# Perceiver block on eight cores: the residual's first half added by an identity product on TensorE, and the first value's bias row multiplied earlier

## The edit

Four things. The matrix X[:, 0:256] is multiplied by the identity into the bank of the output product, so that this bank holds the new X; statistics and normalisation read the bank, and ACT copies it into X after the first normalisation. The bias row of the first value (`h0`) is multiplied, in every layer but the first, in the wait for the second half of the last probabilities, where the identity product stands too. The filler goes from 12 to 10 matmuls and writes another bank. And in the cross attention, the last of the 16 maxima is taken in two halves; the first turned scores wait for the first of them alone.

```diff
-WARM = 12
+WARM = 10
@@ largest(c, g), DVE, cross attention
             dve.wait_ge(part_done, n + 1)
-            nc.vector.tensor_reduce(partmax[:, g, :, c], score[:], AX.X, ALU.max).then_inc(partmax_ready, 1)
+            last = n + 1 == len(part_no)
+            for js in (slice(0, 2), slice(2, 4)) if last else (slice(0, 4),):
+                nc.vector.tensor_reduce(partmax[:, g, js, c], score[:, js], AX.X, ALU.max).then_inc(partmax_ready, 1)
             if c == NC - 1:
-                minus_largest(g, n)
+                minus_largest(g, n + last)
@@ turned_scores(n), PE, cross attention
+            if n < 2:
+                pe.wait_ge(partmax_ready, len(part_no) + n)
             if n == 0:
-                pe.wait_ge(partmax_ready, len(part_no))
@@ ACT, between attention and feed-forward
+            act.wait_ge(ln_normed.sem, ln_normed.at(l, 1))
+            nc.scalar.copy(X[:, 0:256], out_bank(l, 0)[:, 0:256]).then_inc(x_added.sem, 1)
@@ POOL, last layer
-                pool.wait_ge(ln_normed.sem, ln_normed.at(l, 1))
+                pool.wait_ge(x_added.sem, x_added.at(l, 2))
@@ DVE, norm
             dve.wait_ge(chunk_done.sem, chunk_done.at(l, unit_end["wo"]))
-            nc.vector.tensor_tensor(X[:, 0:256], out_bank(l, 0)[:, 0:256], X[:, 0:256], ALU.add).then_inc(x_added.sem, 1)
-            dve.wait_ge(x_added.sem, x_added.at(l, 2))
-            nc.vector.bn_stats(stats[:, 0:6], X[:, 0:256]).then_inc(stats_ready.sem, 1)
+            nc.vector.bn_stats(stats[:, 0:6], out_bank(l, 0)[:, 0:256]).then_inc(stats_ready.sem, 1)
...
-            for h, src in enumerate((X[:, 0:256], shift_bank)):
+            for h, src in enumerate((out_bank(l, 0)[:, 0:256], shift_bank)):
@@ DVE, end of a layer
             dve.wait_ge(half_done.sem, half_done.at(l, 2))
+            dve.wait_ge(x_added.sem, x_added.at(l, 2))
@@ PE, attention
+            def unit_bias(unit):
+
+                n = SPANS[int(unit[1])][1]
+                bias_row(out_of(unit)[:, 0:n], l, 2 * int(unit[1]) + (unit[0] == "h"), lambda rows: rows[:, 0:n])
+
+            def keep_rows():
+
+                nc.tensor.matmul(out_bank(l, 0)[:, 0:256], ident[:], X[:, 0:256], start=False, stop=False)
+
             def turn_probs(a):
                 for g in range(2):
+                    if (a, g) == (1, 1):
+                        keep_rows()
+                        if l:
+                            pe.wait_ge(v_ready.sem, v_ready.at(l, 2))
+                            unit_bias("h0")
                     dst = turn_bank(l, f"p{a}{'ab'[g]}")
@@ PE, behind the attention
-            keep_clock(out_of("h0"), WARM)
+            keep_clock(side_bank, WARM)
@@ ffn_in, PE
-                bias_row(out_of(unit)[:, 0:n], l, 2 * j + (name == "h"), lambda rows: rows[:, 0:n])
+                if unit != "h0" or l == 0:
+                    unit_bias(unit)
```

## What the kernel has to compute

```python
x = x + cross_attention(layernorm(x), ctx, ctx, ...)      # 16 heads, 2048 context rows
x = x + causal_attention(layernorm(x), ...)               # latent keys and values
# the third part is added to x:
for i in range(6):
    x = attn_layer(shift_tokens(x), Wqkv[i], q_scale[i], k_scale[i], Wo[i]) + x
    x = ffn_layer(shift_tokens(x), ln_g[i], ln_b[i], W1[i], b1[i], W2[i], b2[i]) + x

def shift_tokens(t):          # the second half of the columns moves down by one row
    a, s = split(t, 2, -1)
    return concatenate([a, pad(s, one row on top)[:-1]], -1)

def ffn_layer(x, g, bln, W1, b1, W2, b2):
    mu = x.mean(-1); var = ((x - mu) ** 2).mean(-1)
    xn = (x - mu) / sqrt(var + 1e-05) * g + bln
    a, gate = split(xn @ W1 + b1, 2, -1)
    return a * gelu(gate) @ W2 + b2
```

## Where the time went without the edit

| what | value |
|---|---|
| median of 3 runs | 611.28 us (606.04 to 611.62) |
| the profiled execution | 608.15 us, span 606.4 us |
| spans of cores 0 to 3 | 605.6, 606.0, 606.4, 605.1 us, granted clock 0.949 to 0.952 |
| spans of cores 4 to 7 | 587.5, 584.0, 590.6, 588.2 us, granted clock 0.990 to 1.000 |
| slowest core, busy | PE 583.0 us (96%), DVE 427.0 (70%), ACT 328.2 (54%), POOL 105.1 (17%) |
| DMA | 111.52 MB, mean 184 GB/s |
| L1652 filler matmuls, core 4 | 72 in six layers |

### Its profile

How to read it: one execution, slowest core, us unless ns; L and a number is a source line. 1 busy time by engine, 2 the same in 40 slices (tenths; PEclk the granted TensorE clock), 3 DMA queues, 4 the chain that set the end, 5 groups by cost and what they waited for, 6 DMA issues and landing times.

```text
span 606.4 us, 10083 instructions; the slowest of 8 cores (584.0 to 606.4 us)
## 1 busy us (share of the span) xinstructions
PE 583.0 (96%) x3877; PEld 445.6 (73%) x3877; DVE 427.0 (70%) x636; ACT 328.2 (54%) x615; POOL 105.1 (17%) x105
## 2 busy tenths in 40 slices
PE   8999989998989999999999999999999999999997
PEld 5766667884857768877688766987688776888766
DVE  4488876767756776588774978758785778759761
ACT  4333245665334757357743786527674587536731
POOL 2310000000006300081001800045000720007010
PEclk9999999998999998899988999899988999889999
DMA  7452036226118998994589845998369954995000
GB/s 210 105 133 70 1 96 183 73 71 183 53 44 235 296 314 267 299 289 127 195 268 316 258 149 196 283 308 257 141 212 315 272 176 145 289 331 181 5 0 10
DMA packets 65850, 111.52 MB, mean 184 GB/s; under 512 B 6202, under 2 KB 18094, under 8 KB 65804
## 3 DMA queue, kind: packets, MB, share of 16 engines
q1 hardware_dynamic: 65804, 110.88, 59.5%
HBM read 110.74 MB, written 0.13 MB: 183 GB/s over the span
## 4 chain that ended last, share of the span: by engine, by line
PE 62%; ACT 5%; DVE 1%; issue 1%; DVEq 0%
PE proj L1663 14%; PE proj L1692 10%; PE proj L1679 10%; PE proj L1693 10%; PE score L1663 5%; ACT prob L1307 4%; PE proj L1652 3%; PE turnb L1758 2%; PE score L1772 1%; PE turnb L1872 1%; PE proj L1704 1%; PE turnb L1794 1%; PE turnb L1781 1%; ACT ring_hi L1346 1%; PE turnb L1833 1%
## 5 line engine op out<-in xcount | busy, mean ns | idle before, releaser
L1539 DVE TENSOR_TENSOR ring_raw_as<-ring_raw,ring_hi 128x1024 fp32r<-128x1024 f32 (+1 forms) x64 | 69.1, 1129 | 1.7 <-ACT ring_hi L1329 1.7
L1413 POOL TENSOR_TENSOR turned_half<-straight,cur_tab 128x512 f32<-128x512 f32 x24 | 33.8, 1410 | 190.2 <-ACT straight L1288 185.6
L1692 PE MATMUL proj<-ring_hi,x_hi 128*128 128x512 f32 x144 | 60.9, 423 | 0.5 <-ACT x_hi L1279 0.5
L1329 ACT CAST ring_hi<-ring_raw 128x1024 fp32r<-128x1024 f32 (+1 forms) x64 | 59.1, 981 | 2.0 <-DMA ring_raw<-in_L_ffn_Wqkv_dram 2.0
L1679 PE MATMUL proj<-ring_hi,x_lo 128*128 128x512 f32 x144 | 56.4, 406 | 0.0
L1539 DVE TENSOR_TENSOR chunk_low<-chunk,ring_hi 128x1024 fp32r<-128x1024 f32 (+1 forms) x44 | 48.8, 1153 | 1.2 <-ACT ring_hi L1329 1.2
L1421 POOL TENSOR_TENSOR rnorm<-ss,minus_half 128x8 f32<-128x8 f32 x24 | 44.5, 1853 | 2.5
L1679 PE MATMUL proj<-ring_hi,normed_lo 128*128 128x512 f32 (+1 forms) x116 | 44.3, 382 | 0.0
L1692 PE MATMUL proj<-ring_hi,normed_hi 128*128 128x512 f32 (+1 forms) x116 | 44.2, 381 | 0.0
L1307 ACT ACTIVATE prob<-score,negmax,rnorm 128x128 f32<-128x128 f32 x96 | 42.4, 462 | 3.3 <-DVE negmax L1510 3.3
L563 DVE TENSOR_REDUCE partmax<-score_a 128x4 f32<-128x2048 f32 x16 | 36.7, 2291 | 8.4 <-PE score_a L783 8.4
(11 more groups left out here) (247 smaller groups left out, 1379.3 us busy)
## 6 DMA issues: line engine op xcount, KB each, us to landing
ring_raw<-in_L_ffn_Wqkv_dram SPq DMA_DIRECT2D x24, 1024.0 KB, 6.6
ring_raw<-in_L_ffn_W_dram SPq DMA_DIRECT2D x18, 1024.0 KB, 8.3
chunk<-in_L_ffn_W_dram SPq DMA_DIRECT2D x16, 1024.0 KB, 7.7
chunk<-in_L_ffn_Wqkv_dram SPq DMA_DIRECT2D x12, 1024.0 KB, 5.6
ring_raw<-in_L_ffn_Wo_dram SPq DMA_DIRECT2D x6, 1024.0 KB, 7.5
chunk<-in_L_ffn_Wo_dram SPq DMA_DIRECT2D x6, 1024.0 KB, 8.3
ring_raw<-in_L_ffn_W_dram SPq DMA_DIRECT2D x8, 684.0 KB, 6.4
chunk<-in_L_ffn_W_dram SPq DMA_DIRECT2D x4, 684.0 KB, 5.6
```

Source lines behind the costliest of these rows:

```text
L1329: nc.scalar.copy(high_slot(g)[at], raw[g % SLOTS][at]).then_inc(chunk_high.sem, 1)
L1413: nc.gpsimd.tensor_tensor(turned_half[:, r % 2].rearrange("p (h d) -> p h d", h=HALF), straight[:, r % 2].rearrange("p (h d) -> p h d", h= ...
L1539: nc.vector.tensor_tensor(low_part[g % SLOTS][at], raw[g % SLOTS][at], high_slot(g)[at].bitcast(F32), ALU.subtract).then_inc(chunk_low.sem, 1)
L1692: nc.tensor.matmul(dst, hi_lhs[:, t], hi[:, t, 0:n], start=first and t == 0, stop=False)
```

## Expected

PE was taken as the bound, busy almost throughout, with its queue and the chains it waits for deciding. 2.7 + 1.7 + 0.6 less 0.4 gives 4.6 us off 611.28: 606.7 us, range 601 to 611.

## Timing with the edit

Faster: a run takes 0.56% less time than it did.

| | median | spread | runs |
|---|---|---|---|
| kernel before, in this comparison | 604.32 us | 602.25 to 628.4 | 20 |
| changed kernel | 600.52 us | 598.07 to 603.04 | 20 |

The ratio is 0.9944, with a 95% interval of 0.9931 to 0.9957: the change saves 0.56%, about 3.4 us. It is taken from fast runs alone, those in which neither half of the chip ran over 1% longer than the other at a lower clock, and so it differs a little from the ratio of the two medians, 0.9937.

A forecast was written before the change was run, and what follows sets the result against it.

The forecast's parts named there:

- The norm: Output product to first transposes: the residual add leaves the chain, statistics start 0.46 us sooner; six layers give about 2.7 us.
- The fillers: PE's filler matmuls in the norm: two fewer take 0.43 us off PE, so PE follows the shorter chain.
- The wait for the probabilities: PE's 0.89 us idle should fit identity product and bias row, up to 0.1 us lost per layer; 0.4 us subtracted.
- The strongest way to the other side: In the wait for probabilities: the two added matmuls do not fit, PE pays 0.7 us more in each of six layers.
- The bias row: First value's bias row leaves a place where PE is full: 0.3 to 0.4 us in each of five layers, 1.7 us.
- The split maximum: Cross attention: first turned scores start up to 1.1 us sooner, PE waited 0.65 us there; gain about 0.6 us.

The follow-up runs named there:

- the norm's part alone: Kernel before plus identity product, statistics and normalisation from the bank, ACT's copy and 10 fillers; bias row and maximum unchanged; one full-clock run, 588.03 us, no ratio.

## Looking back

### Why the prediction had the places of the gain right, and its time and sizes wrong

The prediction said 606.7 us with a range of 601 to 611, a gain of 4.6 us (0.75%). Measured were 600.52 us and a ratio of 0.9944 (0.9931 to 0.9957), 3.4 us. The direction and the places of the gain were right. The time fell just below the range, and the gain was forecast about a third too large.

**The main cause of the measured outcome.** PE stands still in the norm of each layer until DVE and POOL have the mean, the variance and the first normalised rows. The change takes the add of X's first half out of this chain, as PE adds X itself by an identity product while it waits for probabilities. From the add of X's second half to the first normalisation it takes 3.76 us instead of 4.21 us at full clock. Of these 0.45 us, 0.13 us go back, since the normalisation now reads the bank: 0.54 us instead of 0.42 us. That leaves 0.32 us in each of five layers and 0.37 us in the first, 1.97 us. The bias row outside PE's full stretch gives 0.21 us in five layers, 1.05 us, and the split maximum 0.72 us once. The sum is 3.7 us, 0.62% of 604.32 us and inside the measured interval. With the norm's part alone on the kernel before, the norm took 3.76 us and then 5.40 us to the gelu, and every other stage what it took before; with the bias row put back, the stretch from the gelu to the hidden rows went from 2.81 us to the old 3.02 us. From the first negated maximum of the six layers to the end it was 388.6 us before, 385.7 us with the change and 386.8 us with the norm's part alone.

**The norm, forecast 2.7 us, measured 1.97 us.** The forecast took the 0.46 us between two starts in full. It did not price the first normalisation's new source, though the trace before had the price: the same operation took 0.42 us on the first half of the columns, from X, and 0.54 us on the second half, from the score bank. With X copied by ACT behind the statistics, so that the normalisation reads X again, it takes 0.41 us and the stretch to the gelu 5.27 us, as before the change; the kernel's ratio was then 0.9921 (0.9898 to 0.9944). The Trainium skill, VectorE: DVE Perf Modes, section "Mode 2×_2P — use both read ports for one tensor", says that an operation with one f32 tensor source can have two results a cycle from SBUF but not from PSUM, which has one read port for DVE. By that rule, the trace agrees: the normalisation, which has one tensor source, loses 0.13 us. The statistics take 0.43 us from either.

**The fillers, priced at 0.43 us a layer.** The forecast cut two of the 12 fillers, 0.43 us off PE, so that PE could follow the shorter chain. The cut was needed, but for less: with 12 fillers the changed kernel took 0.07 us more in each of five layers and 0.38 us more in the first, where another small product stands behind the fillers. Without the cut 0.7 us of the norm's 1.97 us would be missing. From the first negated maximum to the end it was 386.4 us instead of 385.7 us; the ratio, 0.9942 (0.9924 to 0.996), is too coarse for it. Two fillers fewer in the kernel before gave no gain, 1.0009 (0.9994 to 1.0024); PE's idle time ahead of the transposes grew from 0.07 to 0.50 us instead. A row that says 0.07 us of idle time behind a PE with a modelled end made PE look as if it were as late as the chain. It was not, as matmuls recorded with 0.38 us follow each other at 0.216 us.

**The wait for the probabilities, forecast 0.4 us lost, measured nothing.** The 0.89 us of idle time hold the identity product (recorded with 0.60 us) and the bias row (0.50 us, both overlapping with what follows): they start at 281.16 and 281.66 us and the transposes of the probabilities at 282.21. From the last division to the add it takes 5.55 us in every kernel, with or without them. The strongest way to the other side, that they do not fit, fell with this.

**The bias row, forecast 1.7 us, measured 1.05 us.** The gap from the bias row's start to the next product's was 0.63 us in the old place, and 0.23 us elsewhere. The forecast took the difference of 0.4 us for the price. The long gap belongs to the place, the first product behind a row of plain f32 products, and stays when another product comes to stand there: with the change the first value product stands there, is recorded with 0.80 us and has its successor 0.64 us later (295.49 to 296.13). Only the bias row's own 0.21 us go away.

**The split maximum, forecast 0.6 us, measured 0.72 us.** PE's wait of 0.65 us is gone and the first exponential starts 0.72 us sooner after the maximum. From there to the reciprocals of the first totals it is 17.23 us with and without the change. How much of it the slowest core keeps is not shown: from the first exponential to the first negated maximum of the six layers the cores take 110.9 to 113.2 us in the kernel before and 110.9 to 115.0 us with the change.

**The time itself.** The range stood on 611.28 us, the median of three runs. Over 20 runs the same kernel took 604.32 us, 7 us less. With the ratio of 0.9944 on 611.28 us the time would have been 607.9 us. So the step that put the time outside the range is the level it started from, and not the size of the gain. The range reached 5.7 us below the forecast, less than this level fell. The granted clock moves it further: in a later comparison eight of the 16 runs of the kernel before took 590 to 592 us, with all cores at 0.99 or more, and seven took 604.5 to 605.5 us, with two or four cores at 0.95. The first profile was of the second kind (0.95 on four cores), and in that of the change all cores were at 0.96 to 0.98. What else raised the first three runs to 606 to 612 us stays open. The gain itself does not hang on this: with all cores at 0.99 or more the change took 586.36 to 588.49 us there, a ratio of 0.9944 again.

**What the clock hides.** In the first trace of the change, the two stretches behind the feed-forward part took 9.52 and 27.61 us instead of 8.48 and 26.98 us on one core, at a granted clock of 0.88 and 0.95. In another trace of the same kernel, at 1.00, they took 8.48 and 26.98 to 27.03 us. The change gives nothing back there.

### What to carry to other kernels

Where PE waits for a chain of small operations, count every one of them with its new source: an operation moved from SBUF to a PSUM bank can give back a part of what the removed one saved, here 0.13 of 0.45 us, and an idle engine can copy the bank beside the chain. Look at each layer by itself: the same two fillers cost 0.07 us in five layers and 0.38 us in the first. Work that PE has to do anyway is free in a wait that it stands through, as far as the wait exceeds it by starts and not by recorded lengths. A gain of half a per cent in a kernel bound by PE is read from stages between marks at the same granted clock, and the forecast of an absolute time needs a range as wide as the clock moves the kernel before.

### What was not expected of the hardware

- Matmuls of 128x128 by 128x512 in bf16 are recorded with 0.38 us and follow each other at 0.216 us; behind a row of them PE is free earlier than the end of the last record says. Behind a recorded idle time of 0.17 us, two more of them delayed the gelu by 0.07 us, where 0.43 us less 0.17 us would be 0.26 us.
- The normalisation of 128x256 in f32 takes 0.41 to 0.42 us from SBUF and 0.53 to 0.54 us from PSUM; the statistics of the same 128x256 take 0.43 us from both.
- The same kernel, unchanged, ran at 590 to 592 us and at 604.5 to 605.5 us in one comparison, with a granted clock of 0.99 or more on all cores and of 0.95 on two or four. The lower clock comes and goes within a layer while PE is busy throughout. On core 4 in the first trace of the change it was 1.00 from 290.70 to 301.00 us, the stages around the norm, with PE busy for 10.09 us of 10.30; 0.81 from 301.10 to 309.20 us, inside the feed-forward part; 1.00 from 309.40 to 314.20 us; 0.81 from 314.50 to 321.90 us; and 1.00 again from 322.10 to 331.40 us. The stages around the norm keep their length to about 0.04 us in all traces.
